# Attention and mixture-of-experts layer: softmax division split between VectorE and ScalarE, queue orders rearranged, q and k weights split by head

## The diff under test

Of the four tiles of a head, DVE divides tiles 0 and 2 and ACT divides tiles 1 and 3 (an ACT Copy with the reciprocal as its scale). The semaphore `normed` becomes one for each of the two engines, and PE waits for both. ACT divides tile 3 at the head of the next slot, and tile 1 at the end of its own. The order of the DVE slot is laid out anew: the q and k cosine product comes before the first low part of the transposed probabilities, reciprocals and row maxima are placed elsewhere, the weight copies come early in the slot. ACT does both half swaps of q and k one after the other, ahead of the exponential of tile 2. The split of the q and k weights becomes two instructions, one for each head of the pair, on DVE and on POOL alike, in two consecutive slots (5 and 6 of each eight, in place of slot 5 alone). The first lines of the diff, which declare the two `normed` semaphores, are left out.

```diff
@@ -245,6 +245,9 @@
 
             return not isinstance(base, int) or 0 <= base + n < of
 
+        def of_head(weights, head):
+            return weights[:].rearrange("p c (part h n) -> p c part h n", part=2, h=2)[:, :, :, head, :]
+
         def couple(k):
 
             return slice(2 * k * P, 2 * (k + 1) * P), slice(2 * k, 2 * (k + 1))
...
@@ -285,7 +288,7 @@
                              x1[:, 0:ZERO_ROWS, :].rearrange("p a d -> p (a d)")).then_inc(cleared, 16)
 
             with sp.Fori(1, PAIRS) as p:
-                sp.wait_ge(wqk_lo, p)
+                sp.wait_ge(wqk_lo, 2 * p)
                 sp.dma_start(wqk_raw[:], wqk_in[bass.ds(p, 1)].rearrange("a p c n -> (a p) c n")).then_inc(wqk_in_s, 16)
                 sp.wait_ge(wv_lo, p)
                 sp.dma_start(wv_raw[:], wv_in[bass.ds(p, 1)].rearrange("a p c n -> (a p) c n")).then_inc(wv_in_s, 16)
...
@@ -341,8 +344,8 @@
                 if part == 0:
 
                     await_(pe, qk_swapped, base + n)
-                    if n % PER_PAIR == 0:
-                        pe.wait_ge(wqk_lo, pair(base, n) + 1)
+                    if n % PER_PAIR < 2:
+                        pe.wait_ge(wqk_lo, 2 * pair(base, n) + n % PER_PAIR + 1)
                 col = (2 * part + head) * DH
                 k = 0
                 for c in range(DC):
...
@@ -404,7 +407,8 @@
             def turn(base, n, j):
 
                 if j == 0:
-                    pe.wait_ge(normed, base * QT + (n * QT + QT))
+                    for done in normed:
+                        pe.wait_ge(done, base * 2 + 2 * (n + 1))
                 await_(pe, pT_lo, base * QT + (n * QT + j - 1))
                 for i in range(QT):
                     mm = pe.transpose(ps_t[j % 2][:, i * P:(i + 1) * P], prob[n % 2][:, i, j * P:(j + 1) * P], ident)
...
@@ -684,6 +688,11 @@
                 nc.scalar.activation(prob[n % 2][:, i, :], ps_s[i % 2][:], ACT.Exp, bias=neg_max[:, n % 2, i:i + 1],
                                      accum_out=row_sum[:, n % 2, i:i + 1]).then_inc(exped, 1)
 
+            def normalise(base, n, i):
+                act.wait_ge(inverted, base * QT + (n * QT + i + 1))
+                nc.scalar.activation(prob[n % 2][:, i, :], prob[n % 2][:, i, :], ACT.Copy,
+                                     scale=inv_sum[:, n % 2, i:i + 1]).then_inc(normed[1], 1)
+
             def split_o(base, n):
 
                 act.wait_ge(mixed, base * QT + (n + 1) * QT)
...
@@ -713,6 +722,8 @@
             def slot(base, s):
                 scoring, mixing, projecting = there(base, s), there(base, s - 1), there(base, s + 2)
                 v_head, v_half = half_at(s, -1)
+                if mixing:
+                    normalise(base, s - 1, 3)
                 if scoring:
                     exp(base, s, 0)
                 if there(base, s - 2):
...
@@ -725,18 +736,18 @@
                     split_pT(base, s - 1, 1)
                 if projecting:
                     swap_qk(base, s + 2, 0)
+                    swap_qk(base, s + 2, 1)
+                if mixing:
+                    split_pT(base, s - 1, 2)
                 if scoring:
                     exp(base, s, 2)
-                if mixing:
-                    split_pT(base, s - 1, 2)
-                if projecting:
-                    swap_qk(base, s + 2, 1)
                 if there(base, v_head):
                     split_v(base, v_head, v_half)
                 if mixing:
                     split_pT(base, s - 1, 3)
                 if scoring:
                     exp(base, s, 3)
+                    normalise(base, s, 1)
                 if s == 6 and isinstance(base, int):
                     split_high(gate_loaded, gate_raw, gate, gate_hi_done)
                     split_high(wsg_loaded, wsg_raw, wsg, wsg_hi_done)
...
@@ -883,7 +894,7 @@
             def normalise(base, n, i):
                 dve.wait_ge(inverted, base * QT + (n * QT + i + 1))
                 nc.vector.tensor_scalar(prob[n % 2][:, i, :], prob[n % 2][:, i, :], inv_sum[:, n % 2, i:i + 1], None,
-                                        ALU.mult).then_inc(normed, 1)
+                                        ALU.mult).then_inc(normed[0], 1)
 
             def rest(out, whole, hi):
                 return nc.vector.tensor_tensor(out, whole, hi.bitcast(F32), ALU.subtract)
...
@@ -919,11 +930,12 @@
                 bank_ = ps_vy if there(base, n + 2) else ps_y[half]
                 nc.vector.tensor_tensor(into, bank_[:], into, ALU.add).then_inc(y_added, 1)
 
-            def split_wqk(base, n):
-
-                dve.wait_ge(wqk_in_s, 16 * (pair(base, n) + 1))
-                await_(dve, qk_proj, base + n)
-                nc.vector.tensor_copy(wqk[0][:], wqk_raw[:]).then_inc(wqk_hi, 1)
+            def split_wqk(base, n, head):
+
+                if head == 0:
+                    dve.wait_ge(wqk_in_s, 16 * (pair(base, n) + 1))
+                await_(dve, qk_proj, base + (n - 1 + head))
+                nc.vector.tensor_copy(of_head(wqk[0], head), of_head(wqk_raw, head)).then_inc(wqk_hi, 1)
 
             def split_wv(base, n):
                 dve.wait_ge(wv_in_s, 16 * (pair(base, n) + 1))
...
@@ -943,43 +955,41 @@
                     invert(base, s - 1, 3)
                 if scoring:
                     row_max(base, s, 0)
-                if mixing:
-                    normalise(base, s - 1, 3)
+                if s % PER_PAIR == PER_PAIR - 2 and there(base, s + 2):
+                    split_wqk(base, s + 2, 1)
+                if s % PER_PAIR == PER_PAIR - 3 and there(base, s + 3):
+                    split_wqk(base, s + 3, 0)
+                if s % PER_PAIR == PER_PAIR - 1 and there(base, s + 1):
+                    split_wv(base, s + 1)
                 if there(base, s + 1) and s > 0:
                     split_qk(base, s + 1)
-                if s % PER_PAIR == PER_PAIR - 1 and there(base, s + 1):
-                    split_wv(base, s + 1)
+                if scoring:
+                    invert(base, s, 0)
                 if there(base, s - 2):
                     split_o(base, s - 2)
                 if scoring:
                     row_max(base, s, 1)
+                if there(base, s + 2):
+                    cos_qk(base, s + 2)
                 if mixing:
                     split_pT(base, s - 1, 0)
-                if there(base, s + 2):
-                    cos_qk(base, s + 2)
-                if scoring:
-                    row_max(base, s, 2)
-                    invert(base, s, 0)
-                if s % PER_PAIR == PER_PAIR - 3 and there(base, s + 3):
-                    split_wqk(base, s + 3)
+                if s % PER_PAIR == 2 and there(base, s - 2):
+                    split_wo(base, s - 2)
                 if mixing:
                     split_pT(base, s - 1, 1)
                 if scoring:
-                    normalise(base, s, 0)
+                    invert(base, s, 1)
                 if there(base, y_head):
                     add_y(base, y_head, y_half)
                 if scoring:
-                    invert(base, s, 1)
-                if s % PER_PAIR == 2 and there(base, s - 2):
-                    split_wo(base, s - 2)
-                if scoring:
-                    invert(base, s, 2)
-                    normalise(base, s, 1)
+                    normalise(base, s, 0)
+                    row_max(base, s, 2)
                 if mixing:
                     split_pT(base, s - 1, 2)
                 if scoring:
+                    invert(base, s, 2)
+                    row_max(base, s, 3)
                     normalise(base, s, 2)
-                    row_max(base, s, 3)
                 if there(base, v_head):
                     split_v(base, v_head, v_half)
                 if mixing:
...
@@ -1035,8 +1045,8 @@
 
             pair_reg = [0]
 
-            dve.wait_ge(wqk_in_s, 16)
-            nc.vector.tensor_copy(wqk[0][:], wqk_raw[:]).then_inc(wqk_hi, 1)
+            for head in range(2):
+                split_wqk(0, 0, head)
             dve.wait_ge(x_in[0], 16)
             nc.vector.tensor_copy(x[0][:, :, 0:S], acc[:, :, 0:S]).then_inc(x_hi[0], 1)
             dve.wait_ge(x_hi[0], 1)
...
@@ -1271,11 +1281,16 @@
                 pool.wait_ge(qk_hi, base + n + 1)
                 rest(qk[n % 2][1][:], qk_rot[:], qk[n % 2][0][:]).then_inc(qk_lo, 1)
 
+            def split_wqk(base, n, head):
+                pool.wait_ge(wqk_hi, 2 * pair(base, n) + head + 1)
+                rest(of_head(wqk[1], head), of_head(wqk_raw, head), of_head(wqk[0], head)).then_inc(wqk_lo, 1)
+
             def split_weights(base, s):
 
                 if s % PER_PAIR == PER_PAIR - 3 and there(base, s + 3):
-                    pool.wait_ge(wqk_hi, pair(base, s + 3) + 1)
-                    rest(wqk[1][:], wqk_raw[:], wqk[0][:]).then_inc(wqk_lo, 1)
+                    split_wqk(base, s + 3, 0)
+                if s % PER_PAIR == PER_PAIR - 2 and there(base, s + 2):
+                    split_wqk(base, s + 2, 1)
```

(6 more changed lines are left out.)

## The computation

```python
# x: (4, 512, 256) float32; 16 heads of width 128
qkv = einsum('bsd,od->bso', x, w_qkv)
q, k = apply_rope(q, cos, sin), apply_rope(k, cos, sin)   # x * cos + rotate_half(x) * sin
logits = einsum('bqhd,bkhd->bhqk', q, k) / sqrt(128)
attn = softmax(logits, axis=-1)
out = einsum('bhqk,bkhd->bqhd', attn, v)
x = layernorm(x + einsum('bso,do->bsd', out.reshape(B, S, H * D), w_out))
x = layernorm(x + moe(x))     # 32 experts, 6 picked per token, plus a shared expert
```

## The kernel as it stood

| quantity | value |
|---|---|
| median of 3 launches | 1102.1 us (1099.23 to 1102.53) |
| the profiled execution, its own time | 1103.98 us |
| its span | 1102.1 us |
| PE busy | 984.9 us, 89% |
| DVE busy | 904.7 us, 82% |
| ACT busy | 609.3 us, 55% |
| POOL busy | 574.5 us, 52% |
| stretch 100 to 930 us: PE, DVE, ACT, POOL busy | 792.09, 736.89, 507.80, 456.55 of 830 us |
| granted PE clock in that stretch | 1.00 of full speed |
| division on DVE (L885), whole kernel | 256 tiles, 226.0 us, mean 883 ns |

### One profiled run, no edit

How to read it: one execution, slowest core, us unless ns; L and a number is a source line. 1 busy time by engine, 2 the same in 40 slices (tenths; PEclk the granted TensorE clock), 3 DMA queues, 4 the chain that set the end, 5 groups by cost and what they waited for, 6 DMA issues and landing times.

```text
span 1102.1 us, 15885 instructions
## 1 busy us (share of the span) xinstructions
PE 984.9 (89%) x5260; PEld 786.0 (71%) x5260; DVE 904.7 (82%) x1663; ACT 609.3 (55%) x1166; POOL 574.5 (52%) x274
## 2 busy tenths in 40 slices
PE   3889999999999999999999999999999998889840
PEld 2677788778877887788778877887788867766430
DVE  4889988998899889988898889888988876863246
ACT  3555566556656666666656665666566666223313
POOL 4456456645664566556655665556555540145534
PEclk9899999999999999999999999999999999899975
DMA  5045000000000000000000000000000005428967
GB/s 209 1 176 197 11 1 10 19 10 0 10 19 10 0 10 13 15 0 10 8 21 0 10 5 24 0 10 0 0 0 0 1 1 176 137 53 222 263 179 232
DMA packets 28124, 56.70 MB, mean 51 GB/s; under 512 B 4416, under 2 KB 18752, under 8 KB 27200
## 3 DMA queue, kind: packets, MB, share of 16 engines
q1 hardware_dynamic: 25024, 51.89, 14.3%
q0 software_dynamic: 3072, 4.46, 2.1%
HBM read 41.13 MB, written 15.20 MB: 51 GB/s over the span
## 4 chain that ended last, share of the span: by engine, by line
PE 52%; DVE 30%; DMA 6%; ACT 5%; issue 5%; POOL 2%; SPq 0%; ACTq 0%; DVEq 0%; POOLq 0%
DVE prob L885 11%; PE ps_s L400 11%; PE ps_qk L350 9%; PE ps_t L410 8%; PE ps_o L421 7%; PE ps_vy L367 7%; PE ps_vy L389 7%; DMA sums<-ey,add_row 5%; DVE pT_lo L889 4%; DVE v_lo L889 4%; DVE neg_max L876 3%; ACT v_hi L710 3%; PE ps_qk L574 1%; DVE inv_sum L881 1%; POOL xg L1340 1%
## 5 line engine op out<-in xcount | busy, mean ns | idle before, releaser
L1266 POOL TENSOR_TENSOR qk_rot<-qk_rot,rope 128x1024 f32<-128x1024 f32 x62 | 149.8, 2416 | 249.1 <-ACT qk_rot L704 249.1
L684 ACT ACTIVATE prob<-ps_s,neg_max 128x512 f32<-128x512 f32 x256 | 177.0, 691 | 132.8 <-DVE neg_max L876 132.0
L885 DVE TENSOR_SCALAR prob<-prob,inv_sum 128x512 f32<-128x512 f32 x256 | 226.0, 883 | 0.1
L695 ACT CAST pT_hi<-ps_t 128x512 fp32r<-128x512 f32 x256 | 150.7, 589 | 90.1 <-PE ps_t L410 48.1
L1262 POOL TENSOR_TENSOR qk_lo<-qk_rot,qk_hi 128x1024 fp32r<-128x1024 f32 x62 | 149.9, 2418 | 79.6 <-DVE qk_hi L907 79.6
L889 DVE TENSOR_TENSOR pT_lo<-ps_t,pT_hi 128x512 fp32r<-128x512 f32 x256 | 174.2, 681 | 14.0 <-ACT pT_hi L695 13.7
L876 DVE TENSOR_REDUCE neg_max<-ps_s 128x1 f32<-128x512 f32 x256 | 174.9, 684 | 12.3 <-PE ps_s L400 12.3
L410 PE MATMUL ps_t<-consts,prob 128*128 128x128 f32 x1024 | 156.9, 276 | 23.9 <-DVE prob L885 22.9
L410 PEld LDWEIGHTS ps_t<-consts,prob 128*128 128x128 f32 x1024 | 120.5, 140 | 70.0 <-DVE prob L885 46.0
L1268 POOL TENSOR_TENSOR qk_rot<-qk_rot,qk_cos 128x1024 f32<-128x1024 f32 x62 | 149.4, 2410 | 4.9
L421 PE MATMUL ps_o<-pT_hi,v_lo 128*128 128x512 f32 x256 | 113.5, 443 | 11.3 <-DVE pT_lo L889 11.1
(11 more groups left out here) (203 smaller groups left out, 2036.2 us busy)
## 6 DMA issues: line engine op xcount, KB each, us to landing
sums<-x SPq DMA_DIRECT2D x6, 1408.0 KB, 13.8
wgu<-in_wgu SPq DMA_DIRECT2D x12, 704.0 KB
wd<-in_wd SPq DMA_DIRECT2D x16, 352.0 KB
wqk_raw<-in_wqk SPq DMA_DIRECT2D x8, 512.0 KB, 3.3
passed<-sums SPq DMA_DIRECT2D x16, 256.0 KB, 4.5
routed<-sums SPq DMA_DIRECT2D x16, 256.0 KB, 5.8
acc<-in_wgu SPq DMA_DIRECT2D x4, 704.0 KB
acc<-in_xT SPq DMA_DIRECT2D x4, 512.0 KB, 9.4
```

The source lines that it names most:

```text
L684: nc.scalar.activation(prob[n % 2][:, i, :], ps_s[i % 2][:], ACT.Exp, bias=neg_max[:, n % 2, i:i + 1], accum_out=row_sum[:, n % 2, i:i + 1 ...
L695: nc.scalar.copy(pT[j % 2][0][:], ps_t[j % 2][:]).then_inc(pT_hi, 1)
L885: nc.vector.tensor_scalar(prob[n % 2][:, i, :], prob[n % 2][:, i, :], inv_sum[:, n % 2, i:i + 1], None, ALU.mult).then_inc(normed, 1)
L1266: nc.gpsimd.tensor_tensor(qk_rot[:], qk_rot[:], rope[:, 1], ALU.mult).then_inc(qk_sined, 1)
```

## A guess before measuring

It took PE as nearly the bound, DVE in the weights slot. Waits of 16.3 + 17.0 = 33.3 us, with a small gain set against a small loss, gave 1102 - 33 = 1069 us, 8 times in 10 between 1056 and 1089.

## Measured

Change in run time: -4.8%.

The changed kernel takes 1048.16 us (median, 1046.09 to 1049.27) against 1101.07 us for the kernel before, a ratio of 0.9518 with a 95% interval of 0.9495 to 0.9541. The profiled execution has a span of 1046.7 us against 1102.1 us, at nearly the same mean granted clock of PE (0.968 against 0.967).

A forecast was written before the change was run, and what follows sets the result against it.

The forecast's parts named there:

- the last division is on the path: Attention stretch: the last division, given to ACT, is done before PE runs out of other work; 16.3 us of waits nearly vanish.
- ACT has room: ACT in a slot: about 0.6 us for each of two divisions, from 8.5 to about 9.7 us of work.
- the term for the plain slots: Attention stretch: PE's waits for the division before the first transpose, 16.3 us in all, nearly vanish.
- a little more: PE's transposes no longer start on an empty pipe: a small further gain, given no number.
- a loss that did not come: Divisions 0 and 2, which stay on DVE beside POOL, lose a little; no number given.
- the weights slots: Seven slots splitting q and k weights: PE's waits of 10.8 + 6.2 = 17.0 us; most of the 2.85 us excess goes.
- The way that the prediction named to a slower kernel: DVE's cosine product before the first low part, then a stretched division: PE waits 0.2 us more per slot, 1115 us; slower 0.08.

## Afterwards

### Why the prediction was right in its direction and too small

**What set the outcome.** In the kernel before, DVE's division of the last tile waited, in 54 of the 64 heads, for a POOL operation that was under way, and PE could not begin the head's transposes until it ended. In a plain slot (one in which no q and k weights are split) this division was recorded at about 1.6 us in place of 0.48 us. Giving only that division to ACT took the kernel from 1100 to 1065.8 us and every plain slot from 13.47 to 12.93 us; cutting POOL's two rotation operations short (which leaves out most of the rotation), with all divisions left on DVE, took it from 1102 to 1048.5 us in one launch and the plain slots to the same 12.93 us. The whole change gives 1048.2 us. PE then works without a gap: 12.93 us busy in a slot of 12.93 us.

**Right: the last division is on the path, and moving it clears the wait.** The prediction said that the last division, given to ACT, would be done before PE ran out of other work. PE's 16.3 us of waits for it vanished.

**Right: ACT has room.** The prediction estimated 0.6 us for a division on ACT and 9.7 us of ACT's work a slot. It measured 0.73 us, and 9.3 to 9.5 us busy.

**Mis-sized: the term for the plain slots.** The prediction took 16.3 us, the sum of PE's idle time before the transposes from 100 to 930 us. Measured from slot lengths, plain slots went from 13.47 to 12.93 us, 0.54 us each. Over the 59 slots behind the one at the memset (their excess at the weights taken apart) that is 32 us, so the term was half of what it should have been. On average 0.32 us of the 0.54 was idle time of PE. The other 0.22 us was recorded as busy: in one plain slot the kernel before had PE busy for 13.16 of 13.43 us, the changed one for 12.93 us with the same matrix work. In the chain of the kernel before, the four transposes that follow the wait stand with 0.66 us, those that follow other work with 0.44 us:

```profile
487.27 0.66 PE ps_t L410 x4
...
490.01 0.44 PE ps_t L410 x4
```

That is the 0.22 us. The prediction named this start on an empty pipe, "a little more", but set it against a loss that did not come and gave it no number. At 0.22 us a slot it was about 13 us.

**Nearly right: the weights slots.** The prediction took 17.0 us in the seven places where the q and k weights are split. Before, the two slots concerned took 14.66 + 15.06 us; two plain ones would take 26.94, so the excess was 2.78 us, 19.5 us in seven, and all of it went. The reason given was half of it. The prediction had DVE lose two slow divisions there, but the trace before has three, of tiles 0, 1 and 2, and only that of tile 1 went to ACT; the last division took 0.47 us in that slot:

```profile
436.49 2.25 DVE L885 TENSOR_SCALAR prob<-prob,inv_sum 128x512 f32<-128x512 f32 x1
...
439.44 2.11 DVE L885 TENSOR_SCALAR prob<-prob,inv_sum 128x512 f32<-128x512 f32 x1
...
442.07 2.01 DVE L885 TENSOR_SCALAR prob<-prob,inv_sum 128x512 f32<-128x512 f32 x1
```

The weights by head alone brought the two slots to 13.71 + 13.87 us, an excess of 0.64. Without them, with two divisions on ACT, an excess of 1.2 us was left. So one part alone takes 2.1 of the 2.78 us and the other 1.6: in these slots they take in part the same waits away, and their gains don't add up.

**Missed: a stretch that was not looked at.** One slot before 100 us took 18.35 us, as the division sat for 5.00 us through two POOL operations, the second a memset. It now takes 12.93 us. The prediction's waits began at 100 us, so these 5.4 us are in no term.

The sum is then 32 + 19.5 + 5.2 (the four slots up to and with the one at the memset) = 56.7 us between the first and the last copy of v, where the prediction had 33.3: of the 23.4 us that it lacked, the plain slots are 15.7, the first slots 5.2 and the weights slots 2.5. The first copy of v comes 1.6 us later, and what follows the last is 0.2 us shorter, which gives the 55.4 us of the two spans. Both ends vary without the change: over all eight kernels the first copy stood at 18.7 to 20.5 us, and the time behind the last was 202.5 to 211.8 us.

**Off: divisions 0 and 2 and the new orders.** The prediction set a small loss for the divisions that stay on DVE beside POOL. They take 0.48 us with few exceptions: only 2 of 128 are recorded over 1 us, where 75 of 256 were. The way that the prediction named to a slower kernel had the cosine product, now ahead of the first low part of the transposed probabilities, cost PE 0.2 us a slot; PE's wait for the low part fell to 1.3 us in all. The new orders, which could be thought the heart of the change, are worth nothing measurable: with the old orders and the other two parts the kernel took 1049.9 us. With the new orders and all four divisions on DVE it took 1119.6 us, slower than before, as the division of tile 1 then waited for POOL's rotation in 60 of 64 heads.

The Trainium skill, page "Perfetto Trace Analysis", section "Optimizing Scalar/DVE Operations", says that moving work from DVE to Scalar may make sense if DVE is saturated. Here DVE was not saturated but held up: with the rotation cut short it did all its 1663 instructions at 78% busy and was not in PE's way.

### What to carry to other kernels

When the mean of one kind of instruction is well above its shortest case, look at the timeline of the engine beside it: each division here that took 1 to 5 us in place of 0.48 ended 0.3 us after a POOL operation. It is worth most to move the one instruction that something waits for; in the attention one division of four gave 35 of the 48 us that two gave, and in the plain slots all of it. Price a removed wait by the length of the repeated step and the busiest engine's own work in it, since idle time alone showed about half of what PE lost, and look through the first stretch of the kernel as well.

### What the runs showed of the hardware that was not expected

- A DVE division from SBUF to SBUF waits for the whole of a POOL operation under way: 0.48 us free, 1.14 us beside a POOL subtraction of 1.29 us, 2.25 us beside one of 2.40 us. With 0.1 to 0.2 us of the POOL operation left when it starts, it takes its usual 0.48 us (65 divisions of the changed kernel). It also waited through two POOL operations with no gap between them, an addition and then a memset, and took 5.00 us. In the changed kernel, where no DVE division meets the memset, another DVE operation from SBUF to SBUF does: the copy of the high part of q and k took 2.91 us in place of 0.69.
- ACT's division of the same tile took 0.73 us on average (728 ns over 128, none above 0.74), also where it started beside a POOL operation.
- Where DVE's division was first, POOL gave a little: in the changed kernel a division starts shortly before most of POOL's rotation operations, and POOL's two rotation operations have means of 2507 and 2539 ns, against 2416 and 2410 ns before.
